# An attention and feed-forward kernel: the second key bank turned ahead, Newton steps on GpSimd, a new order on TensorE

## What was changed

The unit ("keys", 1) becomes the first of UNITS, and an X stands in front of the first P; the string PE_ORDER is a new one throughout. The three Newton steps that refine the inverse deviations of the later rows (7 columns) leave VectorE for GpSimd, as four operations each in place of three; VectorE keeps the first guess. The rounding of the first weights on GpSimd waits until the four normed rows (hn) are there. REST_STEPS shares out VectorE's remaining steps anew.

```diff
--- before.py
+++ after.py
@@ -37,7 +37,7 @@
 COPIES = P // K_ROWS
 LATER = GROUPS - 1
 WARM = (5, 1, 6, 1)
-REST_STEPS = {"opening": 6, "first rows": 4, ("raw", 3): 3, ("keys", 1): 6, ("keys", 2): 3, ("turn_q", 0): 4}
+REST_STEPS = {"opening": 6, "first rows": 4, ("raw", 3): 3, ("keys", 2): 4}
 IN_LOOP = GROUPS - 2
 RING = 6
 PIECES = 4
@@ -49,7 +49,7 @@
 
 FC1_UNITS = [("fc1", f, k) for f in range(FC) for k in range(EH)]
 FC2_UNITS = [("fc2", h, f) for h in range(EH) for f in range(FC)]
-UNITS = [("raw", 3), ("keys", 1), ("keys", 2), ("turn_q", 0), ("turn_h", 0), ("turn_h", 1), ("turn_q", 1), ("keys", 3)]\
+UNITS = [("keys", 1), ("raw", 3), ("keys", 2), ("turn_q", 0), ("turn_h", 0), ("turn_h", 1), ("turn_q", 1), ("keys", 3)]\
     + FC1_UNITS[:3] + [("tops",)] + FC1_UNITS[3:] + [("turn_x", 0), ("turn_x", 1)] + FC2_UNITS
 SIDE = len(UNITS)
 INDEX = {unit: n for n, unit in enumerate(UNITS)}
@@ -58,10 +58,10 @@
 
 
 PE_ORDER = (
-    "SSSSSSPSSXPXPSSSXPSXSSPPSSSXPSSXPXSSSPXSSPXSSPSSXPSSXPSSXPSSXPSS"
-    "PSSPSPSSXPSSXSPPSSXSSXPSSXPSXSPSSPSPSSXPSSXPSSXPSXSSPSXSPSXSPSPS"
-    "SPSSXPSSXPXSSSPPSSXSSPSSPPSXSSPXSSSPXSSPPSXSSSPXSSPXSSPSSPPSSSXP"
-    "SSXPSSXPSSPXSSPXSSPSSXPSSXSPSSXPSSXPSXSPSSPPP"
+    "SSSSSSXPPSSXSSPXSSPXSSPPSSSXPSSXPXSSPSSXSPSSXPSSXPSSXPSSXPSSPSSX"
+    "PSSPPSXSSPSSXPSSPXSXSSPSSXPSSPPSSSXPSSXPSSXPSSXSPSXPSSXSPXSSPSPS"
+    "PSSXSPSSPXSPSSXSSPXSSPSSPPSXSSPXSSSPXSSPXSSPSSPXSSPXSSPSSPPSSSXP"
+    "SXSSPPSSXPSSXSPSSXPSSXSPXSSPSSXPSSXPSXSPSSPPP"
 )
 
 
@@ -97,8 +97,9 @@
     places, unit, projected = {}, 0, 0
     for i, (halves, before, chunks, behind) in enumerate(STEPS):
         for behind_chunks, wanted, weighed in ((False, before, chunks.start), (True, behind, chunks.stop)):
+            weighed = max(weighed, 1)
             g, c = divmod(weighed - 1, CH)
-            if not wanted or not 0 < weighed < CHUNKS or (c < 1 and g) or c > CH - 2:
+            if not wanted or not weighed < CHUNKS or (c < 1 and g) or c > CH - 2:
                 continue
             if projected < min(g, IN_LOOP) and c >= PROJECT_FROM:
                 places[i, behind_chunks] = ("project", projected), weighed - 1, halves.stop - 1
@@ -119,6 +120,7 @@
 WEIGHED_BEFORE = {n: chunks.start for halves, _, chunks, _ in STEPS for n in halves}
 CHECKED_AT = SIDE_AT[UNITS[-1]] + 3
 assert CHECKED_AT < CHUNKS - 1
+assert SCORED_AT[UNITS[-1]] + 1 < HALVES
 for n in range(RING, HALVES):
     assert (n - RING) // 2 < WEIGHED_BEFORE[n]
 
@@ -282,6 +284,7 @@
         first_centred = sem("first_centred")
         centred = sem("centred")
         ln_step = [sem("ln_first_step"), sem("ln_rest_step")]
+        rest_rstd_ready = sem("rest_rstd_ready")
         xn_ready = sem("xn_ready")
         hn_ready = sem("hn_ready")
         q_rows_ready = sem("q_rows_ready")
@@ -513,10 +516,29 @@
                 pool.tensor_scalar(spread_keys(part, REST_KEYS), row_part(part, REST_KEYS), 1.0, 0.0, ALU.mult, ALU.add)\
                     .then_inc(spread[1], 1)
 
+            def newton_step(n):
+
+                part, count = slice(1, 2 * GROUPS), 4 * n
+                if n == 0:
+                    pool.wait_ge(ln_step[1], 2 * LATER + 2 + 2)
+                else:
+                    pool.wait_ge(rest_rstd_ready, count)
+                pool.tensor_tensor(ln_tmp[:, part], ln_rstd[:, part], ln_rstd[:, part], ALU.mult).then_inc(rest_rstd_ready, 1)
+                pool.tensor_tensor(ln_tmp[:, part], ln_tmp[:, part], ln_half[:, part], ALU.mult)._wait_ge(rest_rstd_ready, count + 1)\
+                    .then_inc(rest_rstd_ready, 1)
+                pool.tensor_scalar(ln_tmp[:, part], ln_tmp[:, part], 1.5, 1.0, ALU.add, ALU.mult)._wait_ge(rest_rstd_ready, count + 2)\
+                    .then_inc(rest_rstd_ready, 1)
+                pool.tensor_tensor(ln_rstd[:, part], ln_rstd[:, part], ln_tmp[:, part], ALU.mult)._wait_ge(rest_rstd_ready, count + 3)\
+                    .then_inc(rest_rstd_ready, 1)
+
+            for n in range(NEWTON):
+                newton_step(n)
+
             for g in range(1, GROUPS):
                 pool.tensor_copy(values[:, g, :, 0:HD].rearrange("p (c h) d -> p h c d", h=EH),
                                  q_rows[:, g, :].rearrange("p (h d c) -> p h c d", h=EH, d=HD))._wait_ge(q_rows_ready, g).then_inc(values_ready, 1)
                 square(g)
+            pool.wait_ge(hn_ready, GROUPS)
             round_weights(0)
             for h in range(EH):
                 pool.tensor_scalar(hT_hi[:, h, :], hT[:, h, :], 1.0, 0.0, ALU.mult, ALU.add)._wait_ge(side_free, side_count(0, ("turn_h", h))).then_inc(hT_hi_ready, 1)
@@ -633,7 +655,7 @@
             rows_by_place = "p (c h) d -> p c h d"
             flat_by_place = "p (c h d) -> p c h d"
 
-            def inverse_deviation(step, count, first, last):
+            def inverse_deviation(step, count, first, last, newton=NEWTON):
 
                 part = slice(first, last)
 
@@ -644,7 +666,7 @@
                                   RSQRT_GUESS, ALU.mult, ALU.add)._wait_ge(step, count + 1).then_inc(step, 1)
                 yield
                 count += 2
-                for _ in range(NEWTON):
+                for _ in range(newton):
                     dve.wait_ge(step, count)
                     if last - first == 1:
                         dve.scalar_tensor_tensor(out=ln_tmp[:, part], in0=ln_rstd[:, part], scalar=ln_half[:, part],
@@ -696,8 +718,8 @@
                 dve.tensor_scalar(ln_half[:, GROUPS:2 * GROUPS], ln_mv[:, :, 1], -0.5 * (1.0 + EPS), -0.5 * EPS * EPS,
                                   ALU.mult, ALU.add).then_inc(step, 1)
                 yield
-                yield from inverse_deviation(step, 2 * LATER + 2, 1, 2 * GROUPS)
-                dve.wait_ge(step, 2 * LATER + 2 + 2 + 3 * NEWTON)
+                yield from inverse_deviation(step, 2 * LATER + 2, 1, 2 * GROUPS, 0)
+                dve.wait_ge(rest_rstd_ready, 4 * NEWTON)
                 dve.wait_ge(bq_rows_loaded, 16)
                 for g in range(1, GROUPS):
                     dve.scalar_tensor_tensor(out=q_rows[:, g, :], in0=q_rows[:, g, :], scalar=ln_rstd[:, g:g + 1], in1=bq_bc,
```

## The computation

```python
xn = layernorm(x)                       # x: 2 x 2048 x 256
q = xn @ wq.T + bq                      # 16 heads of 16, reshaped without a transpose
qh = kh = vh = q.reshape(16, 2, 2048, 16)
s = softmax(qh @ kh.T / 16) @ vh        # queries, keys and values are the same rows
s = s.reshape(2, 2048, 256) @ wu.T + bu
h = layernorm(xn) * gamma + beta
y = silu(h @ dequant(fc1) + b1)         # 256 -> 1024
z = y @ dequant(fc2) + b2               # 1024 -> 256
x = x + s * silu(xn + 0.5 * z)
```

## Baseline

| what | value |
|---|---|
| time, three runs | 164.29 us median (164.22 to 164.53) |
| time of the profiled execution | 164.29 us |
| span of the profiled execution, slowest core | 162.6 us (cores 160.4 to 162.6) |
| TensorE matmul busy | 152.4 us (94%) |
| ScalarE busy | 139.9 us (86%) |
| VectorE busy | 80.6 us (50%) |
| GpSimd busy | 41.8 us (26%) |
| idle time of ScalarE in front of exponentials | 6.3 us in 6 waits |
| granted TensorE clock, 34 to 38 us | 0.59; 0.99 to 1.00 in the stretches beside it |

### Its profile

How to read it: one execution, slowest core, us unless ns; L and a number is a source line. 1 busy time by engine, 2 the same in 40 slices (tenths; PEclk the granted TensorE clock), 3 DMA queues, 4 the chain that set the end, 5 groups by cost and what they waited for, 6 DMA issues and landing times.

```text
span 162.6 us, 2763 instructions; the slowest of 8 cores (160.4 to 162.6 us)
## 1 busy us (share of the span) xinstructions
PE 152.4 (94%) x969; PEld 58.4 (36%) x969; DVE 80.6 (50%) x180; ACT 139.9 (86%) x150; POOL 41.8 (26%) x62
## 2 busy tenths in 40 slices
PE   6899898599999999999999999999999999999990
PEld 6584343143334223422323233533322322323270
DVE  1466368916544685350553782116447373233581
ACT  3149949956999999999999999999999999999810
POOL 6024005957990402231433222002100000000300
PEclk9999999969999999999999999999999999999999
DMA  4779500599999999950000000000000000000022
GB/s 89 202 170 320 165 2 0 83 108 112 120 117 111 116 116 112 126 51 0 4 0 0 2 0 4 0 0 0 4 0 0 0 4 0 0 0 0 4 71 71
DMA packets 9459, 9.29 MB, mean 57 GB/s; under 512 B 1121, under 2 KB 8674, under 8 KB 9186
## 3 DMA queue, kind: packets, MB, share of 16 engines
q1 hardware_dynamic: 9440, 9.07, 39.2%
q10 hardware_dynamic: 2, 0.00, 0.0%
HBM read 3.83 MB, written 0.52 MB: 27 GB/s over the span
## 4 chain that ended last, share of the span: by engine, by line
PE 88%; DVE 5%; ACT 3%; issue 2%; DVEq 0%; POOL 0%; POOLq 0%
PE accs L1235 37%; PE scores L1195 25%; PE accs L1173 5%; PE accs L1185 5%; PE scores L1056 3%; ACT ring L608 3%; PE accs L1255 2%; PE accs L1160 2%; DVE hn L711 1%; PE scores L1080 1%; PE accs L1080 1%; PE accs L1067 1%; DVE q_rows L703 1%; PE scores L1097 1%; PE scores L1085 1%
## 5 line engine op out<-in xcount | busy, mean ns | idle before, releaser
L608 ACT ACTIVATE ring<-scores,shift 128x1024 f32<-128x1024 f32 x128 | 131.2, 1160 | 6.3 <-PE scores L1195 6.3
L1235 PE MATMUL accs<-ring,values 128*32 128x512 f32 x512 | 67.5, 608 | 0.6 <-ACT ring L608 0.6
L1195 PE MATMUL scores<-queries,keys 64*128 64x512 f32 x256 | 50.4, 459 | 0.4 <-DVE keys L746 0.2
L1195 PEld LDWEIGHTS scores<-queries,keys 64*128 64x128 f32 x256 | 21.3, 186 | 47.7 <-ACT ring L608 37.9
L828 DVE SCALAR_TENSOR_TENSOR u_half<-accs,s_eighth,u_half 128x512 f32<-128x512 f32 x14 | 10.5, 751 | 19.9 <-PE accs L1185 19.9
L1235 PEld LDWEIGHTS accs<-ring,values 128*32 128x32 f32 x512 | 10.7, 108 | 22.2 <-issue 12.8
L536 POOL TENSOR_SCALAR y_hi<-y_sb 128x512 fp32r<-128x512 f32 x8 | 5.0, 630 | 49.5 <-DVE y_sb L817 49.5
L808 DVE SCALAR_TENSOR_TENSOR y_pre<-accs,cols,y_pre 128x512 f32<-128x512 f32 x8 | 6.0, 749 | 13.3 <-PE accs L1173 13.3
L546 POOL TENSOR_TENSOR xn<-hT,hn 128x256 f32<-128x256 f32 x1 | 0.7, 740 | 38.3 <-DVE hn L833 38.3
L537 POOL TENSOR_TENSOR y_lo_f<-y_sb,y_hi 128x512 f16<-128x512 f32 x8 | 10.3, 1284 | 0.7
L805 DVE TENSOR_SCALAR y_pre<-accs,cols,raised 128x512 f32<-128x512 f32 x8 | 6.5, 810 | 7.3 <-PE accs L1173 7.3
(11 more groups left out here) (128 smaller groups left out, 125.9 us busy)
## 6 DMA issues: line engine op xcount, KB each, us to landing
w_int<-fc_q SPq DMA_DIRECT2D x2, 1024.0 KB, 7.8
keys<-q_hi SPq DMA_DIRECT2D x12, 128.0 KB, 8.6
keys<-q_lo SPq DMA_DIRECT2D x12, 128.0 KB, 9.9
queries<-q_hi SPq DMA_DIRECT2D x12, 64.0 KB, 8.7
queries<-q_lo SPq DMA_DIRECT2D x12, 64.0 KB, 9.5
out_cols<-xn SPq DMA_DIRECT2D x4, 128.0 KB, 2.4
xT<-x_cols SPq DMA_DIRECT2D x1, 384.0 KB, 4.3
x_in<-x_rows SPq DMA_DIRECT2D x1, 384.0 KB, 5.3
```

Of the source, the lines that this page charges most:

```text
L608: act.activation(ring[:, n % RING, :], score_ps[n % SCORE_SLOTS], ACT.Exp, bias=0.0 if again else shift[:, g:g + 1], scale=SCALE)._wait_ge ...
L1195: mm = pe.matmul(target[:, b * QT:(b + 1) * QT], keys[half, g, c, :], queries[half, g, 4 * h:4 * h + 4, :].rearrange("p c n -> p (c n)"), ...
L1235: mm = pe.matmul(acc_ps[g % 2][q * VW:(q + 1) * VW, :], values[:, g, c, :], ring[:, (2 * t + q // 2) % RING, q % 2 * QT:(q % 2 + 1) * QT], ...
```

## Forecast, written ahead of the run

ScalarE's exponentials were taken to set the time, with winnable idle only in the opening: 1.5 + 2.4 = 3.9 us gained, some 0.2 given back, 164.3 - 3.7 = 160.6 us, between 159.5 and 162.8.

## Timing with the edit

New time over old: 0.9843, so faster.

The changed kernel takes 161.94 us (median of four runs; before, in the same rounds, 164.38). The ratio is 0.9843, with a 95% interval of 0.9822 to 0.9864: 1.6% faster, about 2.5 us. One of the four, at 181.18 us, ran in a slower state, with a granted clock of 0.83 on the cores of one die, and the ratio leaves it out. The forecast was 160.6 us.

A forecast was written before the change was run, and what follows sets the result against it.

The forecast's parts named there:

- the key bank: TensorE turns the second key bank before the first weighing, some 4 us sooner, leaving 0.5 us of gap: 1.5 us gained.
- the later gaps: Two opening gaps before exponentials, 1.80 and 1.44 us, following TensorE's wait for the normed rows: 2.4 of 3.24 us gained.
- the new order: TensorE's changed order, two weighings together ahead of the next scores: some 0.2 us given back.
- the first gap: ScalarE's 2.05 us idle in the opening, ended by the ninth score half, which needs the second key bank.
- the opening's gaps: All idle time before exponentials, 6.3 us, lies before 42 us; shortening it moves the end, the 8.7 us tail stays.
- Twelve steps on GpSimd: Chain of twelve small Newton operations at 288 ns each, 3.5 us from 17.8 us, ending at 21.3, before they are needed.
- What brings the normed rows forward: Without nine Newton steps queued, VectorE scales q's rows at about 21.5 us and norms the others at about 24.5.
- The clock: Granted clock loss behind TensorE's wait for the normed rows, 0.59 between 34 and 38 us, should go with that wait.

## Afterwards

### Why the prediction was right in direction and too large

The main cause of the 2.5 us: VectorE has the scaled rows of q, the splitting of q and the normed rows of the later groups ready sooner, so that TensorE no longer waits 0.9 us in front of turning the rows of q and 1.75 us in front of turning the normed rows, and ScalarE's exponentials, the bound, no longer wait for TensorE there. With this alone (Newton steps on GpSimd, VectorE's new order, the weights rounded behind the normed rows), under TensorE's old order and with the key bank where it was, the kernel took 161.64 us, ratio 0.9822, against 0.9843 for the whole change.

The forecast added 1.5 us for the key bank and 2.4 us for the later gaps and took off 0.2 us for the new order. In the profiled executions, on the cores whose clock held, the whole change closed 1.57 us of the first gap and 2.0 us of later ones; it opened 0.72 us of new gaps and added some 0.15 us outside the gaps: 2.7 us from the first exponential to the end of the last.

- **ScalarE bounds, and only the opening's gaps can be won.** Right: from the first to the last exponential a core took 139.2 us before and 136.5 after, and the gaps fell from 4.4 to 1.6 us.
- **The earlier key bank gains 1.5 us.** This step failed. The gap did shrink, from 2.04 to 0.47 us. But the gain was counted as if the bank alone brought it and nothing took it back. With the bank alone moved, the kernel took 165.02 us, ratio 1.0013 (0.9981 to 1.0044): the gap shrank only to 1.17 us, as the last raw projection and two weighings then stood ahead of the ninth score half, TensorE still waited for the normed rows, and two cores were granted half the clock behind that wait. With bank and TensorE's order both put back, nothing was lost: 136.6 us from the first exponential to the last against 136.5. What the bank is worth alone within the new order was not run.
- **The new order gives back 0.2 us.** Too small. Against the changed kernel with TensorE's old order, two gaps of 0.36 us appeared at 63 and 64.5 us, one in the opening is 0.40 us instead of 0.25, and the time outside the gaps, from the first exponential to the last, is 134.9 us instead of 134.4. Together, 0.7 + 0.15 + 0.5, they are about what the first gap's closing (1.94 to 0.47 us) brought over the old order.
- **The later gaps hold 3.24 us, of which 2.4 are won.** Mis-sized: 1.80 + 1.44 us were read on one core, the only one whose granted clock fell, to 0.50 between 34 and 36 us. On the other seven cores the two gaps were 1.15 and 0.54 us, and 0.30 stood ahead of them. All of this, 2.0 us, was won. The core that was read had begun its exponentials 1.25 us before another one with the same span of 162.6 us, so its extra 1.5 us did not add to the kernel's time. By itself, under TensorE's old order, this part of the change took 1.8% off, some 2.9 us.
- **Twelve steps on GpSimd take 3.5 us and are done in time.** Right, with luck in the size: the chain took 3.47 us, but each step took 0.20 us and some 0.09 us passed before the next began, where the forecast priced 0.288 us of work without a pause. The rows of q were scaled from 23.40 us, which is 22.1 us when counted from the same first exponential as the forecast's 21.5. But the place the steps went to was not what mattered. As nine operations on VectorE, in 2.9 us in which it had been idle, they gave the same time (161.69 us, ratio 0.9819); on VectorE behind the last raw projection they cost 163.68 us, ratio 0.9944.
- **What brings the normed rows forward.** The prediction named the Newton steps alone. The order of the rows belongs to it: with only the normed rows put ahead of the scales and the splitting, and the Newton steps left, the kernel took 163.87 us (0.9978); with the steps in the idle time as well, and the scaled rows behind the second key bank, 162.54 us (0.9897). The steps moved with the normed rows left where they were, weren't run.
- **The weights rounded behind the normed rows.** The change also holds GpSimd's rounding of the first weights back until the normed rows are there, and the forecast has no term for it. The traces put some 0.9 us of VectorE's queue on it: two small operations on the scales took 0.58 and 0.60 us beside the start of the rounding and 0.16 us each ahead of it. The remaining difference, 0.9897 to 0.9822, goes with it and with the Newton steps on GpSimd instead of VectorE; the two were not run apart, but up to the normed rows both traces agree within 0.02 us.
- **The clock.** Right that the loss goes: after the change the granted clock is 1.00 between 34 and 38 us on every core. But before it only one core had lost it (0.59), and another, which had not, was as late.

### What to carry to other kernels

Read a gap on several cores before summing it: the page's core may have a fault of its own, and only what the late cores share moves the time of the slowest. Where several engines wait on one queue, look for its idle time first: nine operations moved into 2.9 idle microseconds of VectorE did as much as giving them to another engine. And price two gaps in a row by experiment, since what closing the first wins can be lost at the second: with the key bank alone moved, the gap behind the normed rows grew from 1.15 to 2.8 us on two cores, where the granted clock fell to 0.50, and the kernel gained nothing.

### What the runs showed of the hardware

- Small VectorE operations take longer beside GpSimd: scaling 14 columns took 0.16 us where GpSimd was idle, 0.60 us where an operation of its rounding of 128x512 weights (some 0.6 us each) had just begun, and 0.67 us in the kernel before, beside a copy on GpSimd. The Trainium skill, GPSIMD Engine Reference, section "Key points", says that GpSimd shares its SBUF interfaces with VectorE and contends with VectorE instructions in a two-port mode or with two SBUF inputs. The trace agrees in that there is contention, 0.16 against 0.60 us; by which port, and in which mode the operations ran, no run here shows.
- The granted clock did not follow from TensorE's wait alone: with 1.25 and 1.14 us busy in the 3.0 us up to the end of the wait, one core kept 1.00 and another fell to 0.50. With the key bank alone moved, all eight cores waited 1.84 to 1.87 us at the same place; two fell to 0.50 and six kept 1.00. What decides it stays open. No core of the changed kernel fell there, where the wait is gone.
- The eight cores began their exponentials between 13.2 and 14.8 us, in every kernel, in changing order. It comes from the opening, ahead of everything that was changed, and a core's span moves with it; behind the last exponential the cores of the kernel before took another 8.1 to 8.9 us.
